# A graph-and-expert network on one core: every indirect gather without a largest index, value gathers and logits in another order

## The chip, the cores and the metric

The kernel runs on one core of a Trainium2 chip. The metric is the device time in microseconds (us) of one execution. TensorE is the matrix engine (PE in the profile, PEld its weight loads), VectorE is DVE, ScalarE is ACT, GpSimd is POOL and SyncE is SP; a q behind a name is that engine's queue of register and DMA-issuing instructions.

## The reference, cut to what matters

x is 4096 rows of 128 floats, adj a 4096 x 4096 matrix with a full diagonal and, off it, an entry with chance 0.000488, about two a row. Four layers follow each other:

```python
x = x + _L0_gnn_ref(_layernorm(x), adj, adj, ...)       # graph attention, 3 heads, and two GRU cells
x = x + _L0_ffn_ref(_layernorm(x)[None], ...)[0]         # 30 iterations
x = x + _L1_gnn_ref(_layernorm(x), adj, ...)             # adj @ (a polynomial layer)
x = x + _L1_ffn_ref(_layernorm(x)[None], ...)[0]         # 8 experts, top 2
# within the first:
node_support = node_adj_norm @ h
hp = (node_adj > 0) @ hW;  hm = (node_adj < 0) @ hW
e_plus = leaky_relu(concat([hp, hm], 1) @ a)[:, 0]
att = softmax(where(edge_adj > 0, e_plus[None, :], NEG_INF) ..., axis=1)
edge_support += att * edge_adj @ hW
```

## The kernel before, in words

The rows lie on 128 partitions in 32 tiles; four tiles are a quad, and there are 8 quads. The kernel finds where adj has entries and then works with gathered rows alone.

**Search** (`extract`). SyncE loads adj tile by tile (2 MB each) into three buffers (line 294); a buffer is free again once ScalarE has taken its signs (line 316). TensorE folds the signs into 512 bins (`fold`), VectorE picks the largest bins (`pick`, lines 353 to 356) and, quad by quad, turns them into indices: `decode` gives each row its first two entries (slots 0 and 1, "direct", line 419) and `resolve` the further ones, brought to a list of at most 128 "edges" a tile (slot 2, line 459). Each of the three slots of a tile is one indirect gather of 128 rows, so a quad has 12 of them. Beside the search, TensorE turns x and multiplies it into six logits a row (`turn_rows`, `logits`); VectorE writes normalised rows and logits into a table (`normal_rows`, `put_logits`), which SyncE stores to DRAM as t_rows. SyncE issues these stores and the adj loads from one queue. ScalarE takes the signs of the diagonal, read by a DMA of 4-byte elements (lines 325 to 329), before its first sign of adj.

GpSimd issues all gathers, in one written order. In the search, from the moment the table is stored: for each quad 8 direct gathers of g from t_rows, 4 edge gathers, and then some of the 96 value gathers, which fetch the cells of adj themselves (line 751). 36 of these lie in the search, 6 behind each of quads 1 to 6, and 8 more open the next block.

An absent entry has the index NODES, a row of zeros that every table has as row 4096, and a value index beyond the last cell; `bounds_check` is the largest index, and rows whose index is beyond it are skipped.

**Attention** (`attend`, a block of its own). TensorE waits for 12 weight loads (`w_in`, line 1302), then sums the logits of the last quad's neighbours (`neighbour_sums`, lines 730 to 733). VectorE forms e (line 1169), SyncE stores it (line 1083), and GpSimd gathers eg from it, 12 a quad and 12 value gathers behind each quad until they are used up (lines 1096 to 1104). VectorE works ahead by a quad: `to_rows(q)` (line 1194) needs slot 2, TensorE's `rows_of(q)` (line 1315) brings it to the rows, `shift(q)` (line 1201) makes the logits, `weigh(q)` needs the values. For each tile VectorE then spreads the weights (`spread_one`, line 1237), and TensorE multiplies: `sums` (line 1331), and `cells`, which ends with line 1358. All these orders are written out in the loops over t below.

The FFN, the polynomial layer and the experts follow in blocks of their own. The last gathers the rows yg with the same indices and multiplies them by the same values.

Of the kernel before, what the change touches and what calls it, by code (L numbers as in the profile page):

```python
# [43 lines left out]
FAR_VALUE = 2.0 ** 12  # L44
POOL_CONSTS = 12
EARLY_VALUES = 36
GAP_VALUES = 8
CHUNKS = 3
# [118 lines left out]
def extract(k, d):  # L167
# [7 lines left out]
    with st:  # L175
# [135 lines left out]
        def _(act):  # L311
# [16 lines left out]
            act.wait_ge(d_in, 16)  # L328
            nc.scalar.activation(diag_sign[:, :], k.dcol[:, :], ACT.Sign).then_inc(diag_signed, 1)
            for i in range(EARLY):  # L330
                sign(i)
                if i < EARLY - 1:
                    put_turned(2 * i + 2)
                    put_turned(2 * i + 3)
            for t in range(EARLY, TILES):
# [14 lines left out]
        def _(dve_):  # L350
# [18 lines left out]
            def decode(q):  # L369
# [35 lines left out]
                for j in range(QUAD):  # L405
# [13 lines left out]
                nc.vector.scalar_tensor_tensor(k.idx[:, ts, 0:2], k.key[:, ts, 0:2], -1.0, skip[:, :, 0:2],  # L419
                                               ALU.add, ALU.add).then_inc(direct_ready, 1)  # L420
                nc.vector.scalar_tensor_tensor(k.value_idx[:, ts, 0:2], skip[:, :, 0:2], FAR_VALUE, value_at[:, :, 0:2],
                                               ALU.mult, ALU.add)
# [22 lines left out]
            def resolve(q):  # L445
# [11 lines left out]
                nc.vector.scalar_tensor_tensor(k.value_idx[:, ts, 2], skip[:, :, 2], FAR_VALUE, value_at[:, :, 2],  # L457
                                               ALU.mult, ALU.add)
                nc.vector.scalar_tensor_tensor(k.idx[:, ts, 2], found[:, :], -1.0, skip[:, :, 2],
                                               ALU.add, ALU.add).then_inc(edge_ready, 1)  # L460
# [10 lines left out]
            nc.vector.memset(k.val[:, :, :], 0.0)  # L471
# [19 lines left out]
            for i in range(2):  # L491
                dve_.wait_ge(x_in[i], 16)
                layer_stats(k, dve_, link, x, stats_in, slice(i * TILES // 2, (i + 1) * TILES // 2))
                if i == 0:
                    dve_.wait_ge(folded, 1)
                    nc.vector.tensor_copy(wa[:, :], bank_a[:, 0:2 * HEADS]).then_inc(wa_put, 1)
            dve_.wait_ge(wa_averaged, 1)
            nc.vector.scalar_tensor_tensor(wa_c[:, :], bank_a[:, 8:8 + 2 * HEADS], -1.0 / C, wa[:, :],
                                           ALU.mult, ALU.add).then_inc(wa_centred, 1)
# [14 lines left out]
            for g in range(4):  # L514
                normal_rows(g)
            dve_.wait_ge(diag_signed, 1)
# [4 lines left out]
            for i in range(EARLY):  # L521
                put_logits(2 * i)
                put_logits(2 * i + 1)
                if i < 2:
                    normal_rows(2 * i + 4)
                    normal_rows(2 * i + 5)
                pick(i)
# [36 lines left out]
        def _(pe):  # L564
# [68 lines left out]
            pe.wait_ge(wa_centred, 1)  # L633
            for i in range(EARLY):
                logits(2 * i)
                logits(2 * i + 1)
                if i < EARLY - 1:
                    turn_rows(2 * i + 2)
                    turn_rows(2 * i + 3)
                fold(i)  # L640
# [26 lines left out]
        def _(pool):  # L667
# [37 lines left out]
            for q in range(QUADS):  # L705
# [12 lines left out]
                if q >= 1:  # L718
                    value_gathers(k, d, pool, range((q - 1) * EARLY_VALUES // (QUADS - 2),
                                                    min(q, QUADS - 2) * EARLY_VALUES // (QUADS - 2)))  # L720
# [27 lines left out]
def gather_value(k, d, t, n):  # L748

    cells = d["adj"].rearrange("i (j o) -> (i j) o", o=1)  # L750
    k.nc.gpsimd.indirect_dma_start(  # L751
        out=k.val[:, t, n:n + 1], out_offset=None, in_=cells,
        in_offset=bass.IndirectOffsetOnAxis(ap=k.value_idx[:, t, n:n + 1], axis=0),
        bounds_check=NODES * NODES - 1, oob_is_err=False).then_inc(k.val_in[t // QUAD % 2], 16)


def gather(nc, to, table, index):

    return nc.gpsimd.indirect_dma_start(  # L759
        out=to, out_offset=None, in_=table, in_offset=bass.IndirectOffsetOnAxis(ap=index, axis=0),  # L760
        bounds_check=NODES, oob_is_err=False)
# [247 lines left out]
def attend(k, d):  # L1009
# [8 lines left out]
    with st:  # L1018
# [51 lines left out]
        gathered = [k.sem(f"e_gathered{i}") for i in range(2)]  # L1070
        PAIRS = TILES // 2
        FIRST_VALUE, VALUES = EARLY_VALUES + GAP_VALUES, 12
# [19 lines left out]
        @block.gpsimd  # L1092
        def _(pool):
            value_gathers(k, d, pool, range(EARLY_VALUES, FIRST_VALUE))
            pool.wait_ge(stored, 16)
            for q in range(QUADS):
                if q >= 2:

                    pool.wait_ge(gathered[q % 2], QUAD_GATHERS * (q // 2))
                for t in range(q * QUAD, (q + 1) * QUAD):  # L1100
                    for n in range(CHUNKS):
                        gather(nc, eg[:, t, n, :], k.e_all, k.idx[:, t, n:n + 1]).then_inc(gathered[q % 2], 16)
                value_gathers(k, d, pool, range(min(FIRST_VALUE + q * VALUES, TILES * CHUNKS),
                                                min(FIRST_VALUE + (q + 1) * VALUES, TILES * CHUNKS)))
# [58 lines left out]
        def _(dve_):  # L1163
# [27 lines left out]
            def to_rows(q):  # L1191

                dve_.wait_ge(gathered[q % 2], QUAD_GATHERS * (q // 2 + 1))
# [3 lines left out]
            def shift(q):  # L1197
                ts = quad_of(q)
                dve_.wait_ge(rowed, q + 1)
# [101 lines left out]
        def _(pe):  # L1301
            pe.wait_ge(w_in, 16 * WEIGHTS)
            neighbour_sums(k, pe, QUADS - 1)
            dense.tensor(pe)
            for cell, whh in enumerate((whh_e, whh_n)):
# [1117 lines left out]
```

## Time and profile before

| | |
|---|---|
| device time, median of 3 runs | 1427.57 us (1426.92 to 1428.98) |
| the profiled execution | 1427.76 us, its span 1426.0 us |
| PE busy | 1148.0 us (81%) |
| DVE busy | 1061.7 us (74%) |
| POOL busy | 903.5 us (63%) |
| ACT busy | 787.4 us (55%) |
| mean granted clock of TensorE | 0.876 |

A busy share is an average over stages with different limits. In the timeline each row is one instruction or a run of equal ones: start, duration, engine, line, operation, output and inputs, and in brackets how long the engine stood before it and what released it. "issue" is time in which an engine waited for nothing that the profile shows.

### The profile page before, as it was taken

The page shows a single profiled execution, that of the slowest core. Times are in us where ns is not written, and L with a number is a line of the kernel's source. Part 1 is how long each engine was busy: PE and PEld are TensorE (multiplying, and loading weights), DVE is VectorE, ACT ScalarE, POOL GpSimd, SP SyncE. Part 2 cuts the span into 40 slices and gives each one's busy share as a digit, 9 for nine tenths or more (in the row PEclk, how much of TensorE's full clock was granted, in tenths as well). Part 3 has the DMA queues.
Part 4 walks back from the last instruction along what each step waited for, and adds up shares of the span by engine and source line. Part 5 has one row for each costly group of instructions (what it writes and reads, how often), then busy time and mean ns, then how long its engine had stood idle before and what let it go on. Part 6 is the DMA issues. An engine that isn't in the chain of part 4 may idle for free. (4 is left out here: it accounts for less than half of the span.)

```text
span 1426.0 us, 24582 instructions
## 1 busy us (share of the span) xinstructions
PE 1148.0 (81%) x5825; PEld 736.9 (52%) x5836; DVE 1061.7 (74%) x4652; ACT 787.4 (55%) x1519; POOL 903.5 (63%) x967
## 2 busy tenths in 40 slices
PE   4766863138899995199999999999959998199998
PEld 3323422124445553177777777777734444155555
DVE  6557664225666774899999999999958887488996
ACT  3656660003334432399999999999923333044443
POOL 3247777477777300499999999999932222766550
PEclk9867565558989998599999999999979999599999
DMA  8999981200000000000000000000000000211110
GB/s 297 406 357 375 402 321 41 62 2 5 9 12 9 12 8 22 2 2 0 0 0 0 0 0 0 0 0 0 0 31 16 15 15 1 82 49 49 42 49 15
DMA packets 37334, 96.49 MB, mean 68 GB/s; under 512 B 20706, under 2 KB 26895, under 8 KB 32786
## 3 DMA queue, kind: packets, MB, share of 16 engines
q1 hardware_dynamic: 14862, 80.45, 14.3%
q0 software_dynamic: 12288, 13.10, 4.4%
q10 hardware_dynamic: 10116, 2.16, 0.8%
q8 instruction: 27, 0.44, 0.1%
q14 instruction: 41, 0.34, 0.1%
HBM read 89.14 MB, written 6.54 MB: 67 GB/s over the span
## 5 line engine op out<-in xcount | busy, mean ns | idle before, releaser
L1758 PE MATMUL ffn_bank_z<-ffn_wc,ffn_turned 128*128 128x128 f32 x1920 | 278.9, 288 | 0.0
L1758 PEld LDWEIGHTS ffn_bank_z<-ffn_wc,ffn_turned 128*128 128x128 f32 x1920 | 233.1, 191 | 54.6 <-issue 54.6
L1724 POOL TENSOR_TENSOR ffn_rstd<-ffn_moments,minus_half 128x4 f32<-128x4 f32 x240 | 241.9, 1008 | 23.1 <-DVE ffn_moments L1706 18.4
L1697 DVE BATCH_NORM_STATS2 ffn_stats<-ffn_silu 128x6 f32<-128x128 f32 x960 | 199.6, 271 | 1.1 <-ACT ffn_silu L1663 1.1
L1731 POOL TENSOR_TENSOR ffn_scaled<-ffn_silu,ffn_rstd 128x384 f32<-128x384 f32 x240 | 198.9, 829 | 0.0
L1685 DVE SCALAR_TENSOR_TENSOR ffn_blend<-ffn_tanh,ffn_bank_z 128x512 f32<-128x512 f32 x232 | 159.6, 688 | 23.3 <-ACT ffn_tanh L1657 6.2
L1747 PE MATMUL ffn_bank_t<-ident,ffn_scaled 128*128 128x128 f32 x960 | 145.5, 275 | 25.7 <-POOL ffn_scaled L1731 25.7
L759 POOL DMA_INDIRECT g<-t_rows,idx x96 | 97.3, 1014 | 87.2 <-DMA t_rows<-row_to_edge 41.8
L1663 ACT ACTIVATE ffn_silu<-ffn_blend 128x512 f32<-128x512 f32 x240 | 151.2, 630 | 0.0
L1668 ACT ACTIVATE ffn_turned<-ffn_bank_t 128x512 f32<-128x512 f32 x240 | 143.4, 598 | 7.9 <-PE ffn_bank_t L1747 7.1
L316 ACT ACTIVATE signs<-adj_rows 128x4096 bf16<-128x4096 f32 x32 | 115.3, 3617 | 52.8 <-DMA adj_rows<-in_adj 52.8
L1657 ACT ACTIVATE ffn_tanh<-ffn_bank_z 128x512 f32<-128x512 f32 x232 | 137.7, 593 | 0.0
L1747 PEld LDWEIGHTS ffn_bank_t<-ident,ffn_scaled 128*128 128x128 f32 x960 | 113.9, 142 | 26.6 <-POOL ffn_scaled L1731 26.6
L759 POOL DMA_INDIRECT eg<-e_rows,idx x96 | 102.3, 1065 | 37.6 <-issue 37.6
L1909 DVE SCALAR_TENSOR_TENSOR poly_sums<-poly_bank_w,poly_node,poly_sums 128x128 f32<-128x128 f32 x384 | 102.3, 343 | 31.8 <-ACT poly_sums L1872 16.5
L759 POOL DMA_INDIRECT yg<-y_rows,idx x96 | 105.3, 1096 | 28.7 <-issue 28.7
L1939 PE MATMUL poly_bank_w<-poly_w,poly_ht 128*128 128x512 f32 x256 | 121.3, 619 | 0.0
L751 POOL DMA_INDIRECT val<-in_adj,value_idx x96 | 98.3, 1024 | 33.9 <-issue 27.7
L1331 PE MATMUL att_bank_s<-att_spread,g 128*128 128x512 f32 x192 | 97.2, 647 | 2.7 <-DVE att_spread L1237 2.7
L1675 ACT ACTIVATE ffn_scaled<-ffn_silu,ffn_rstd 128x128 f32<-128x128 f32 x240 | 97.1, 404 | 0.5 <-POOL ffn_rstd L1724 0.5
L1706 DVE BATCH_NORM_AGGREGATE ffn_moments<-ffn_stats 128x2 f32<-128x9 f32 x960 | 94.9, 162 | 0.4 <-DVE ffn_stats L1697 0.4
L599 PE MATMUL bank_w<-signs,digit_weight 128*128 128x512 bf16 x246 | 93.0, 538 | 2.2 <-issue 2.2
(333 smaller groups left out, 1907.5 us busy)
## 6 DMA issues: line engine op xcount, KB each, us to landing
adj_rows<-in_adj SPq DMA_DIRECT2D x32, 2048.0 KB, 13.5
x<-in_x SPq DMA_DIRECT2D x2, 1024.0 KB, 6.6
own_h<-t_rows SPq DMA_DIRECT2D x16, 128.0 KB, 2.2
y_rows<-y SPq DMA_DIRECT2D x4, 512.0 KB, 2.6
out<-x SPq DMA_DIRECT2D x8, 256.0 KB, 2.0
g<-t_rows,idx POOLq DMA_INDIRECT x96, 7.0
val<-in_adj,value_idx POOLq DMA_INDIRECT x96, 2.7
eg<-e_rows,idx POOLq DMA_INDIRECT x96
```

The costliest lines, as they stand in the source:

```text
L316: nc.scalar.activation(signs[t % SIGNS][:, :], a[t % BUFFERS][:, :], ACT.Sign).then_inc(signed, 1)
L759: return nc.gpsimd.indirect_dma_start(out=to, out_offset=None, in_=table, in_offset=bass.IndirectOffsetOnAxis(ap=index, axis=0), bounds_ch ...
L1657: nc.scalar.activation(tanh[j % 2][:, :, :], source(j, base), ACT.Tanh).then_inc(s_tanh, 1)
L1663: nc.scalar.activation(act_out[j % QUADS][:, :, :], blend[j % 2][:, :, :], ACT.Silu).then_inc(s_silu, 1)
L1668: nc.scalar.activation(turned_sb[j % 2][:, :], bank_t[j % 4][:, :], ACT.Copy).then_inc(s_copy, 1)
L1685: nc.vector.scalar_tensor_tensor(blend[j % 2][:, :, :], tanh[j % 2][:, :, :], 0.01, source(j, base), ALU.mult, ALU.add).then_inc(s_blend, 1)
L1697: ins = nc.vector.bn_stats(stats[j % 2][:, q, 0:6], act_out[j % QUADS][:, q, :])
L1724: nc.gpsimd.tensor_tensor(rstd[j % 4][:, :], moments[j % 4][:, :, 1], k.minus_half[:, 0:QUAD], ALU.pow).then_inc(s_rstd, 1)
L1731: nc.gpsimd.tensor_tensor(scaled[j % QUADS][:, 0:n, :], act_out[j % QUADS][:, 0:n, :], rstd[j % 4][:, 0:n].rearrange("p (q o) -> p q o", o ...
L1747: mm = nc.tensor.transpose(bank_t[j % 4][:, q * C:(q + 1) * C], scaled[j % QUADS][:, q, :], k.ident[:, :])
L1758: mm = nc.tensor.matmul(out, turned_sb[j % 2][:, q * C:(q + 1) * C], k.ffn_wc[:, :], start=False, stop=(q == QUAD - 1))
L1939: nc.tensor.matmul(bank_w[n][:, :], lhs, k.poly_w2[:, 4 * n:4 * n + 4, :], start=True, stop=True).then_inc(wide, 1)
```

## The change

It has four parts.

- No gather has a `bounds_check` any more. VectorE clamps the indices instead: row indices to at most NODES, value indices to between 0 and the last cell. For this `decode` and `resolve` each have one more linked instruction. A value index of an absent entry now points at some cell of adj, which is fetched; it is multiplied by a row of zeros. The memset of val goes.
- In the search the 36 value gathers lie 9 behind each of quads 1 to 4.
- The logits of the table come earlier: the product wa_centred is made between the two halves of the statistics, TensorE multiplies `logits(2i + 2)` and the next before `fold(i)`, VectorE puts them two groups earlier, and ScalarE waits for the diagonal after its first sign of adj.
- In the attention, TensorE waits for the weights behind the neighbour sums. GpSimd gathers three quads before any value, the edge slot of each quad first and on a semaphore of its own, and from quad 4 on each quad is followed by the values of one quad. `to_rows` waits for the edge slot alone, `shift` for the two direct ones.

```diff
 FAR_ROW = NODES + 1.0
-FAR_VALUE = 2.0 ** 12
+LAST_CELL = NODES * NODES - 1.0
 POOL_CONSTS = 12
...
 GAP_VALUES = 8
+VALUE_QUADS = 4
 CHUNKS = 3
...
             put_turned(1)
-            act.wait_ge(d_in, 16)
-            nc.scalar.activation(diag_sign[:, :], k.dcol[:, :], ACT.Sign).then_inc(diag_signed, 1)
             for i in range(EARLY):
...
                     put_turned(2 * i + 3)
+                if i == 0:
+                    act.wait_ge(d_in, 16)
+                    nc.scalar.activation(diag_sign[:, :], k.dcol[:, :], ACT.Sign).then_inc(diag_signed, 1)
             for t in range(EARLY, TILES):
...
                 link_c(nc.vector.tensor_scalar(here[:, :, :], k.key[:, ts, 2:ROW_SLOTS], 0.0, None, ALU.is_gt))
-                nc.vector.scalar_tensor_tensor(k.idx[:, ts, 0:2], k.key[:, ts, 0:2], -1.0, skip[:, :, 0:2],
-                                               ALU.add, ALU.add).then_inc(direct_ready, 1)
-                nc.vector.scalar_tensor_tensor(k.value_idx[:, ts, 0:2], skip[:, :, 0:2], FAR_VALUE, value_at[:, :, 0:2],
-                                               ALU.mult, ALU.add)
+                link_c(nc.vector.tensor_tensor(skip[:, :, 0:2], skip[:, :, 0:2], k.key[:, ts, 0:2], ALU.add))
+                nc.vector.tensor_scalar(k.idx[:, ts, 0:2], skip[:, :, 0:2], -1.0, float(NODES),
+                                        ALU.add, ALU.min).then_inc(direct_ready, 1)
+                nc.vector.tensor_scalar(k.value_idx[:, ts, 0:2], value_at[:, :, 0:2], 0.0, LAST_CELL, ALU.max, ALU.min)
...
                 link_c(nc.vector.tensor_scalar(skip[:, :, 2], found[:, :], 0.0, FAR_ROW, ALU.is_le, ALU.mult))
-                nc.vector.scalar_tensor_tensor(k.value_idx[:, ts, 2], skip[:, :, 2], FAR_VALUE, value_at[:, :, 2],
-                                               ALU.mult, ALU.add)
-                nc.vector.scalar_tensor_tensor(k.idx[:, ts, 2], found[:, :], -1.0, skip[:, :, 2],
-                                               ALU.add, ALU.add).then_inc(edge_ready, 1)
+                nc.vector.tensor_scalar(k.value_idx[:, ts, 2], value_at[:, :, 2], 0.0, LAST_CELL, ALU.max, ALU.min)
+                link_c(nc.vector.tensor_tensor(skip[:, :, 2], skip[:, :, 2], found[:, :], ALU.add))
+                nc.vector.tensor_scalar(k.idx[:, ts, 2], skip[:, :, 2], -1.0, float(NODES),
+                                        ALU.add, ALU.min).then_inc(edge_ready, 1)
                 nc.vector.tensor_tensor(k.hot[:, ts, :],
...
             nc.vector.memset(mask_o[:, :], 0x00800000)
-            nc.vector.memset(k.val[:, :, :], 0.0)
             dve_.wait_ge(made, 1)
...
                     nc.vector.tensor_copy(wa[:, :], bank_a[:, 0:2 * HEADS]).then_inc(wa_put, 1)
-            dve_.wait_ge(wa_averaged, 1)
-            nc.vector.scalar_tensor_tensor(wa_c[:, :], bank_a[:, 8:8 + 2 * HEADS], -1.0 / C, wa[:, :],
-                                           ALU.mult, ALU.add).then_inc(wa_centred, 1)
+                    dve_.wait_ge(wa_averaged, 1)
+                    nc.vector.scalar_tensor_tensor(wa_c[:, :], bank_a[:, 8:8 + 2 * HEADS], -1.0 / C, wa[:, :],
+                                                   ALU.mult, ALU.add).then_inc(wa_centred, 1)
...
                 normal_rows(g)
+                if g >= 2:
+                    put_logits(g - 2)
             dve_.wait_ge(diag_signed, 1)
...
             for i in range(EARLY):
-                put_logits(2 * i)
-                put_logits(2 * i + 1)
-                if i < 2:
-                    normal_rows(2 * i + 4)
-                    normal_rows(2 * i + 5)
+                if i < EARLY - 1:
+                    if i < 2:
+                        normal_rows(2 * i + 4)
+                        normal_rows(2 * i + 5)
+                    put_logits(2 * i + 2)
+                    put_logits(2 * i + 3)
                 pick(i)
...
             pe.wait_ge(wa_centred, 1)
+            logits(0)
+            logits(1)
+            turn_rows(2)
+            turn_rows(3)
             for i in range(EARLY):
-                logits(2 * i)
-                logits(2 * i + 1)
                 if i < EARLY - 1:
-                    turn_rows(2 * i + 2)
-                    turn_rows(2 * i + 3)
+                    logits(2 * i + 2)
+                    logits(2 * i + 3)
+                if i < EARLY - 2:
+                    turn_rows(2 * i + 4)
+                    turn_rows(2 * i + 5)
                 fold(i)
...
                 if q >= 1:
-                    value_gathers(k, d, pool, range((q - 1) * EARLY_VALUES // (QUADS - 2),
-                                                    min(q, QUADS - 2) * EARLY_VALUES // (QUADS - 2)))
+                    value_gathers(k, d, pool, range(min(q - 1, VALUE_QUADS) * EARLY_VALUES // VALUE_QUADS,
+                                                    min(q, VALUE_QUADS) * EARLY_VALUES // VALUE_QUADS))
...
         out=k.val[:, t, n:n + 1], out_offset=None, in_=cells,
-        in_offset=bass.IndirectOffsetOnAxis(ap=k.value_idx[:, t, n:n + 1], axis=0),
-        bounds_check=NODES * NODES - 1, oob_is_err=False).then_inc(k.val_in[t // QUAD % 2], 16)
+        in_offset=bass.IndirectOffsetOnAxis(ap=k.value_idx[:, t, n:n + 1], axis=0)).then_inc(k.val_in[t // QUAD % 2], 16)
...
     return nc.gpsimd.indirect_dma_start(
-        out=to, out_offset=None, in_=table, in_offset=bass.IndirectOffsetOnAxis(ap=index, axis=0),
-        bounds_check=NODES, oob_is_err=False)
+        out=to, out_offset=None, in_=table, in_offset=bass.IndirectOffsetOnAxis(ap=index, axis=0))
...
         gathered = [k.sem(f"e_gathered{i}") for i in range(2)]
+        edge_gathered = [k.sem(f"e_edge_gathered{i}") for i in range(2)]
         PAIRS = TILES // 2
-        FIRST_VALUE, VALUES = EARLY_VALUES + GAP_VALUES, 12
+        FIRST_VALUE = EARLY_VALUES + GAP_VALUES
         WEIGHTS = 12
...
             pool.wait_ge(stored, 16)
-            for q in range(QUADS):
+
+            def fetch(q):
+                ts = range(q * QUAD, (q + 1) * QUAD)
                 if q >= 2:
-                    pool.wait_ge(gathered[q % 2], QUAD_GATHERS * (q // 2))
-                for t in range(q * QUAD, (q + 1) * QUAD):
-                    for n in range(CHUNKS):
+                    pool.wait_ge(edge_gathered[q % 2], 16 * QUAD * (q // 2))
+                    pool.wait_ge(gathered[q % 2], 32 * QUAD * (q // 2))
+                for t in ts:
+                    gather(nc, eg[:, t, 2, :], k.e_all, k.idx[:, t, 2:3]).then_inc(edge_gathered[q % 2], 16)
+                for t in ts:
+                    for n in range(2):
                         gather(nc, eg[:, t, n, :], k.e_all, k.idx[:, t, n:n + 1]).then_inc(gathered[q % 2], 16)
-                value_gathers(k, d, pool, range(min(FIRST_VALUE + q * VALUES, TILES * CHUNKS),
-                                                min(FIRST_VALUE + (q + 1) * VALUES, TILES * CHUNKS)))
+
+            values = [FIRST_VALUE] + [QUAD * CHUNKS * (v + 1) for v in range(3, QUADS)]
+            fetch(0)
+            fetch(1)
+            fetch(2)
+            value_gathers(k, d, pool, range(values[0], values[1]))
+            fetch(3)
+            for q in range(4, QUADS):
+                fetch(q)
+                value_gathers(k, d, pool, range(values[q - 3], values[q - 2]))
...
-                dve_.wait_ge(gathered[q % 2], QUAD_GATHERS * (q // 2 + 1))
+                dve_.wait_ge(edge_gathered[q % 2], 16 * QUAD * (q // 2 + 1))
                 nc.vector.tensor_tensor(e_spill[:, :, :, :], over_heads(k.mask[:, quad_of(q), :], SPILL),
...
                 ts = quad_of(q)
+                dve_.wait_ge(gathered[q % 2], 32 * QUAD * (q // 2 + 1))
                 dve_.wait_ge(rowed, q + 1)
...
         def _(pe):
-            pe.wait_ge(w_in, 16 * WEIGHTS)
             neighbour_sums(k, pe, QUADS - 1)
             dense.tensor(pe)
+            pe.wait_ge(w_in, 16 * WEIGHTS)
             for cell, whh in enumerate((whh_e, whh_n)):
...
```

## Rows read from the trace of the kernel before

**Rows 1.** Windows: us, then PE, PEld, DVE, ACT, POOL busy (x), PEclk, DMA share, GB/s.

```profile
240.00:260.00 20.00, 0.00 (x0) 0.00 (x0) 0.39 (x2) 0.00 (x0) 11.66 (x13) 0.50 0.27 40
...
500.00:550.00 50.00, 49.88 (x193) 27.33 (x192) 37.09 (x90) 18.29 (x41) 0.00 (x0) 1.00 0.03 8
```

**Rows 2.** Timeline of POOL in the search: start us, us, what [idle before <-releaser].

```profile
104.05 1.00 POOL L759 DMA_INDIRECT g<-t_rows,idx  x1 [7.58 <-DVE idx L459]
...
128.90 1.00 POOL L759 DMA_INDIRECT g<-t_rows,idx  x1 [1.67 <-DVE idx L459]
...
250.86 1.00 POOL L759 DMA_INDIRECT g<-t_rows,idx  x1 [0.30 <-issue]
```

**Rows 3.** Groups by form on POOL: 100:252, then 275:477.

```profile
L759 POOL DMA_INDIRECT g<-t_rows,idx x76 | 76.4, 1005 | 32.0 <-issue 22.8 <-DVE idx L459 9.2
...
L751 POOL DMA_INDIRECT val<-in_adj,value_idx x36 | 36.0, 1000 | 11.0 <-issue 9.7 <-DVE idx L419 1.2
...
L759 POOL DMA_INDIRECT eg<-e_rows,idx x96 | 102.3, 1065 | 37.6 <-issue 37.6
...
L751 POOL DMA_INDIRECT val<-in_adj,value_idx x52 | 54.3, 1044 | 15.8 <-issue 15.8
```

**Rows 4.** ACT and SP at the start (timeline), then windows there.

```profile
26.23 0.23 ACT L329 ACTIVATE diagonal_sign<-dcol 128x32 f32<-128x32 f32 x1 [16.31 <-DMA dcol<-in_adj]
...
29.99 0.36 SPq L294 DMA_DIRECT2D adj_rows<-in_adj  x1
...
24.00:27.00 3.00, 0.00 (x0) 0.00 (x0) 0.51 (x1) 0.77 (x2) 0.00 (x0) 1.00 0.37 2
27.00:30.00 3.00, 0.00 (x0) 0.00 (x0) 2.42 (x11) 3.00 (x2) 0.00 (x0) 1.00 0.25 91
30.00:33.00 3.00, 2.76 (x6) 0.97 (x8) 0.00 (x0) 3.00 (x3) 0.00 (x0) 1.00 0.65 213
```

**Rows 5.** Timeline between search and attention, all engines.

```profile
265.97 1.00 POOL L751 DMA_INDIRECT val<-in_adj,value_idx  x1 [0.30 <-issue]
...
268.78 1.05 PE L730 MATMUL bank_six<-g,ident 128*128 128x24 f32 x4 [31.50 <-DMA att_new_bias_rows<-in_bih_n]
...
271.55 0.36 DVE L1169 COPY e<-bank_six 128x192 f32<-128x192 f32 x1 [14.30 <-PE bank_six L733]
...
273.04 0.33 SPq L1083 DMA_DIRECT2D e_rows<-e_pack  x1
...
275.62 1.00 POOL L759 DMA_INDIRECT eg<-e_rows,idx  x1 [8.65 <-issue]
```

**Rows 6.** Timeline of DVE, first quad of the attention.

```profile
292.75 0.34 DVE L1194 TENSOR_TENSOR e_spill<-edge_slot,eg 128x168 f32<-128x168 f32 x1 [13.45 <-DMA eg<-e_rows,idx]
295.18 0.18 DVE L1201 TENSOR_TENSOR logit<-eg,far 128x24 f32<-128x24 f32 x1 [2.09 <-PE att_bank_e L1315]
```

**Rows 7.** Timeline of PE in the attention.

```profile
302.73 4.79 PE L1331 MATMUL att_bank_s<-att_spread,g 128*128 128x512 f32 x6 [2.68 <-DVE att_spread L1237]
...
325.14 1.94 PE L1315 MATMUL att_bank_e<-e_spill,edge_to_row 128*128 128x42 f32 x8 [13.97 <-DVE e_spill L1194]
...
454.15 0.98 PE L1315 MATMUL att_bank_e<-e_spill,edge_to_row 128*128 128x42 f32 x8
...
481.61 0.98 PE L1315 MATMUL att_bank_e<-e_spill,edge_to_row 128*128 128x42 f32 x8
...
549.35 2.74 PE L1331 MATMUL att_bank_s<-att_spread,g 128*128 128x512 f32 x6
...
554.94 0.81 PE L1358 MATMUL att_bank_g<-att_wih_n,att_support_t 128*128 128x384 f32 x2
```

**Rows 8.** Line 759's yg gathers (ns min/median/max), one in the timeline, a piece of the chain.

```profile
L759 POOL DMA_INDIRECT yg<-y_rows,idx x96: 996/1007/1795, 1215.3 to 1382.3; - x96
...
1215.27 1.12 POOL L759 DMA_INDIRECT yg<-y_rows,idx  x1 [0.58 <-issue]
...
1216.09 0.03 POOLq L759
```

## The prediction

> **What bounds the kernel now.** I read the page first and took from it that no engine is the bound of the whole: GpSimd, VectorE, ScalarE and TensorE lead in different stages. The windows by stage come next. They show, behind the search, a hole in which TensorE does nothing at all and its granted clock is 0.50, and late in the attention TensorE busy throughout at 1.00 [rows 1]. The timeline of GpSimd explains the hole. From the gather at 104.05, the first edge gather of quad 1, which waited for VectorE's index, to the last at 250.86 GpSimd is never free but for one wait of 1.67 us [rows 2]. Each gather takes 1.00 us and is followed by 0.30 us of "issue": a pitch of about 1.305 us [rows 2, 3]. So the end of the search is set by when that gather may start and by the pitch of the 111 that follow it. VectorE is through with the search at 240, before the last gather (the window from 240 holds two of its instructions, 0.39 us) [rows 1].
>
> After the search the chain is: TensorE's last neighbour sums, queued behind the wait for all twelve weight loads, start at 268.78; VectorE copies them at 271.55; SyncE stores e at 273.04; GpSimd, idle for 8.65 us, starts the eg gathers at 275.62 [rows 5]. Then the attention: VectorE can spread quad 0 only once all its 12 gathers are there (292.75), and TensorE must turn them before the logits at 295.18 [rows 6]; the first sums start at 302.73, and the next tile starts 22 us later, after TensorE has stood 13.97 us because quad 1's gathers are queued behind 12 value gathers [rows 7]. The stages behind (FFN, polynomial, experts) use the same indices but not the edited orders.
>
> **The start of the search.** At the start ScalarE stands 16.31 us for the diagonal's 4-byte loads, and its first sign comes after that; the next adj load, which needs the first sign, is issued at 29.99 [rows 4]. In the three windows from 24 to 33 the DMA engines are busy 0.37, 0.25 and 0.65 of 3 us each: 3 x (0.63 + 0.75 + 0.35) = 5.2 us idle [rows 4]. With the wait moved behind the first sign and logits 0 and 1 put early, that load can be issued while the third is still moving, so these 5.2 us come back; from there the loads are the pace until the end of the search. The clamps add two small linked VectorE instructions a quad. The nearest such row, a 128x24 one, takes 0.18 us [rows 6]; VectorE waits for TensorE ahead of most of them, so I charge 0.5 us in all to the first index that counts. Net: the gather of 104.05 starts 4.7 us earlier, at 99.3. From both sides: nothing gained, if the diagonal lands no sooner and everything stays behind it, and 6 us.
>
> **GpSimd's order in the search.** 36 value gathers stay in the search, 9 behind each of quads 1 to 4 in place of 6 behind each of 1 to 6. The number is the same, so the stretch is too, but for its waits: the row at 128.90 waited 1.67 us for an index, a wait that three more value gathers (3.9 us) cover [rows 2]. 111 pitches of 1.305 are 144.9 us; 99.3 + 144.9 = 244.2 against 250.86. **Search: -6.6 us.**
>
> **The start of the attention.** The wait for weights moves behind the neighbour sums, which can then start with the block, at about 257. With the spans of before: 2.77 us to the copy, 1.49 to the store, 2.58 to the next gather [rows 5], e is there at 263.8. The 8 value gathers of the gap are still running then: the last starts at 265.97 and takes 1.30 with its issue [rows 5], so the first eg gather is at 267.3, not 275.6: -8.3 us. A margin of 3.4 us covers the store sharing the DMA engines with the weights; without it the gain shrinks one for one. The edge gathers of a quad now go first, on a semaphore of their own. So quad 0's rows are turned while its 8 direct gathers run, and the logits start where the spread did, 295.18 - 292.75 = 2.4 us sooner [rows 6]. VectorE's bias work, which still waits for the weights, takes the freed time between the store of e and the first gathers to land. **Attention's start: -10.7 us.**
>
> **The stalls in the attention.** Undisturbed, a quad takes 481.61 - 454.15 = 27.46 us [rows 7]. All eight are 219.7; less the two 0.98 us pieces of quad 0 that lie before the first sums, plus 4.79 - 2.74 = 2.05 for the first sums at the low clock [rows 7], 219.8. The stretch from 302.73 to 554.94 + 0.81 is 253.0 us [rows 7]. If no gather is late the difference, 33.2 us, is gained. Are they late? The new queue is three quads of gathers, 4 values, quad 3, then for each quad its 12 gathers and its 12 values. In the frame in which the first eg gather is at 267.3 and the first sums at 292.0, at a pitch of (102.3 + 54.3)/148 + 0.30 = 1.36 us [rows 3] and 2.8 us to land (quad 0's last gather began near 275.62 + 11 x 1.305 = 290.0, and its reader at 292.75 [rows 5, 6]): quad 1's edges (16th gather) land at 290.5; quad 7's edges (128th) at 442.8, needed at 292.0 + 6 x 27.46 = 456.8; its direct ones (136th) at 454, needed some 6 us after that; its values (148th) at 470, needed around 478. All are in time, the last two by 8 us. **Stalls: -33.2 us.**
>
> **The indices.** The largest index goes from all 384 gathers. No gather of this kernel is without one, so no row has its price. The register move that goes with it takes 0.03 us and lies at 1216.09, inside the gather that is busy from 1215.27 for 1.12 us [rows 8]: it is covered, and its going gives nothing. What GpSimd spends comparing 128 indices is unseen. One hint: value gathers, which had rows beyond the largest index to skip, take as long as g gathers, which had none (1000 and 1005 ns) [rows 3], so the skipping is free either way, and the cells now fetched in place of skipped ones cost GpSimd nothing. Bounds: from below the cost of a whole issue elsewhere, 0.33 us on SyncE [rows 5], 0.7 less a gather; from above the slowest gather, 1.795 [rows 8], 0.8 more. I take no change, nearest to these equal rows. Behind the attention only the first 12 yg gathers would lie on the path. The memset that goes is one small instruction in front of a wait for x: nothing. The clamps also run beside the gathers; g gathers average 1005 ns and eg gathers 1065, beside a denser VectorE [rows 3], and 32 clamping instructions are too few to move that.
>
> The Trainium skill (SBUF — State Buffer) has a rule against such clamps: VectorE in a two-port mode holds the port pair that GpSimd needs to write descriptors, and the other then blocks for the whole instruction. By the 0.18 us row, 32 of them would block GpSimd for at most 5.8 us, all in the search, and the time would be 1383; the gathers that run longer in the attention [rows 3] lean the same way. The sum does without it.
>
> **The sum.** The profiled execution took 1427.76 us around a span of 1426.0, 0.2 above the median of 1427.57. 1427.76 - 6.6 - 10.7 - 33.2 = 1377.3; on the median about **1377 us**. This kernel's runs spread by 0.15%, so 0.2% (2.9 us) is what a measurement can tell from no change.
>
> **Rivals.**
> 1. *The gathers become cheaper without a largest index.* For: nothing shows what the comparison costs. Against: the equal 1000 and 1005 ns. At 0.2 us less, the search would gain 111 x 0.2 = 22 us were GpSimd the only bound; but VectorE's end at 240, now about 235, caps it: some 10 us. The gap's 8 gathers give 1.6, quad 0's 12 give 2.4, the first 12 of yg 2.4: together 16, so 1361 us. By 0.7 less it would be near 1350, since the cap holds.
> 2. *The attention does not reach 219.8 us*, since the clock falls in the unbroken stretch or since the gathers come late after all. For: VectorE is denser beside them, and the margin is 8 us over 136 gathers, 0.06 each. Against: 500 to 550 us, with TensorE busy 49.88 of 50, was granted 1.00 [rows 1]. Losing two thirds of the 33 gives 1399 us. The start giving only half, by a late store of e, belongs here at 1382.
> 3. *Slower: a gather costs more unchecked*, one mechanism in the queue of GpSimd. A surplus of x us costs 111x in the search, 20x at the start, 12x at yg and 147x, less the 8 us of margin, in the attention: 290x - 8 eats the 50.5 us from x = 0.20 on. At 0.3 the time would be 1377 + 79 = 1456 us. For it only the upper bound above; against it the value gathers' equal price.
> 4. *The reordering does nothing*, because the waits named are not what releases GpSimd. Then 1427, and no change. The rows at 275.62 and 325.14 name them [rows 5, 7], so this is nearly excluded.
>
> **How the numbers follow.** Forecast 0.52, cheaper gathers 0.28, attention or start short 0.15, dearer gathers 0.04, nothing 0.01. The forecast's own range is 1369 to 1386: the start's bounds, and 3 us on the stalls. The range of 8 in 10 takes in the cheaper gathers down to 0.6 us less and the mild end of the short attention: 1352 to 1391. Faster 0.95, no change 0.02, slower 0.03 (part of the dearer gathers still ends ahead).
>
> **What would show it.** In the profile after: the adj load of line 294 issued well ahead of 29.99 and no DMA hole from 24 to 33; the last g gather near 244; no wait of GpSimd ahead of the first eg gather; one wait for eg at quad 0 and none later; first sums to last product in 220 us; the gathers' mean at 1.00 us and their pitch at 1.305, or not. The prediction is wrong if the mean of a gather moves by more than 0.03 us, if VectorE still waits for eg past quad 0, or if the clock in the attention is below 0.95.

## The result, and the profile after

The kernel after the change takes 1374.5 us (median of 4 runs, 1372.4 to 1378.7), the one before 1427.2 us in the same session (4 runs): a ratio of 0.963, 95% interval 0.961 to 0.966, or -52.7 us. The prediction was 1377. The profiled execution of after took 1378.69 us around a span of 1377.0, 49.1 us less than the one of before.

The granted TensorE clock has a mean of 0.885 (before 0.876). GpSimd is busy 883.7 us, TensorE 1143.9, VectorE 1065.5.

The groups of gathers on GpSimd, 100 to 247 us and then 262 to 456; the fields behind the bar are busy us, mean ns, and what ended the idle time. They answer to [rows 3].

```profile
L767 POOL DMA_INDIRECT g<-t_rows,idx x76 | 73.3, 965 | 33.8 <-issue 22.2 <-DVE idx L461 7.4 <-DVE idx L422 4.2
L760 POOL DMA_INDIRECT val<-in_adj,value_idx x36 | 34.6, 961 | 11.0 <-issue 11.0
...
L767 POOL DMA_INDIRECT eg<-e_rows,idx x96 | 96.1, 1001 | 29.3 <-issue 28.9 <-DMA eg<-e_rows,idx 0.3
L760 POOL DMA_INDIRECT val<-in_adj,value_idx x53 | 52.3, 987 | 16.2 <-issue 16.2
```

Each group's mean fell by 0.04 to 0.06 us. The undisturbed gather takes 0.94 where it took 1.00, the issue behind it still 0.30; so its pitch is 1.25 us in place of 1.305. A few longer gathers keep the mean above that.

GpSimd's timeline in the search and behind it, against [rows 2, 5]:

```profile
99.62 1.14 POOL L767 DMA_INDIRECT g<-t_rows,idx  x1 [5.81 <-DVE idx L461]
...
222.45 1.14 POOL L767 DMA_INDIRECT g<-t_rows,idx  x1 [1.58 <-DVE idx L461]
...
231.51 0.99 POOL L767 DMA_INDIRECT g<-t_rows,idx  x1 [4.18 <-DVE idx L422]
...
245.59 0.94 POOL L767 DMA_INDIRECT g<-t_rows,idx  x1 [0.30 <-issue]
252.45 0.94 POOL L760 DMA_INDIRECT val<-in_adj,value_idx  x1 [5.91 <-POOLq L176]
...
261.36 0.94 POOL L760 DMA_INDIRECT val<-in_adj,value_idx  x1 [0.30 <-issue]
262.61 0.94 POOL L767 DMA_INDIRECT eg<-e_rows,idx  x1 [0.30 <-issue]
```

The first edge gather of quad 1 and the last gather are 4.4 and 5.3 us earlier. Two waits for an index, late in the search, are new (before had none there). The eg gathers follow the gap's value gathers without a wait, 13.0 us earlier than before; the 8.65 us wait is gone.

The start, against [rows 4]: ScalarE, SyncE, then windows (us; PE, PEld, DVE, ACT, POOL busy; PEclk, DMA share, GB/s).

```profile
15.09 3.62 ACT L317 ACTIVATE signs<-adj_rows 128x4096 bf16<-128x4096 f32 x1 [5.17 <-DMA adj_rows<-in_adj]
...
32.56 0.23 ACT L336 ACTIVATE diagonal_sign<-dcol 128x32 f32<-128x32 f32 x1 [12.45 <-DMA dcol<-in_adj]
...
21.63 0.45 SPq L295 DMA_DIRECT2D adj_rows<-in_adj  x1
22.35 13.65 SPq L305 DMA_DIRECT2D t_rows<-edge_to_row  x2
36.32 0.33 SPq L295 DMA_DIRECT2D adj_rows<-in_adj  x1
...
24.00:27.00 3.00, 3.00 (x14) 2.41 (x13) 0.00 (x0) 0.00 (x0) 0.00 (x0) 1.00 1.16 361
27.00:30.00 3.00, 2.40 (x8) 0.88 (x8) 0.00 (x0) 0.00 (x0) 0.00 (x0) 1.00 1.01 404
30.00:33.00 3.00, 0.00 (x0) 0.00 (x0) 0.18 (x1) 0.44 (x2) 0.00 (x0) 0.83 0.37 119
33.00:36.00 3.00, 0.21 (x1) 0.10 (x1) 3.00 (x13) 3.00 (x1) 0.00 (x0) 0.50 0.00 0
36.00:39.00 3.00, 2.17 (x11) 2.17 (x11) 3.00 (x12) 3.00 (x4) 0.00 (x0) 0.50 0.82 255
```

The first sign is 11 us earlier and the fourth adj load 8.4 us earlier, as intended, and the old hole from 24 to 30 is filled. But the diagonal's sign now comes at 32.56 in place of 26.23, and SyncE stands in front of a table store from 22.35 to 36.00. The hole is at 30 to 37 instead, and no smaller: 3 x (0.63 + 1.00 + 0.18) = 5.4 us idle, before 5.2.

Between search and attention and in the attention (TensorE and VectorE), against [rows 5, 6, 7]:

```profile
251.96 1.02 PE L739 MATMUL bank_six<-g,ident 128*128 128x24 f32 x4 [12.19 <-PEq L176]
...
267.58 1.65 PE L1328 MATMUL att_bank_g<-att_whh_e,ones 128*128 128x384 f32 x2 [12.92 <-DMA att_new_bias_rows<-in_bih_n]
...
286.87 5.06 PE L1353 MATMUL att_bank_s<-att_spread,g 128*128 128x512 f32 x6 [2.68 <-DVE att_spread L1259]
...
295.43 0.98 PE L1337 MATMUL att_bank_e<-e_spill,edge_to_row 128*128 128x42 f32 x8
...
322.89 0.98 PE L1337 MATMUL att_bank_e<-e_spill,edge_to_row 128*128 128x42 f32 x8
...
506.04 0.81 PE L1380 MATMUL att_bank_g<-att_wih_n,att_support_t 128*128 128x384 f32 x2
...
275.35 0.32 DVE L1215 TENSOR_TENSOR e_spill<-edge_slot,eg 128x168 f32<-128x168 f32 x1
279.27 0.23 DVE L1223 TENSOR_TENSOR logit<-eg,far 128x24 f32<-128x24 f32 x1 [3.61 <-DMA eg<-e_rows,idx]
...
480.00:500.00 20.00, 20.00 (x74) 10.55 (x73) 14.72 (x34) 6.45 (x16) 0.00 (x0) 1.00 0.03 7
```

The wait for the weights ends at 267.58 and no neighbour sum stands behind it. The spill products of quads 1 and 2 (295.43 and 322.89, exactly 27.46 apart, the predicted period) have no wait, where quad 1 had waited 13.97. From the first sums to the end of the last product it is 506.85 - 286.87 = 220.0 us in place of 253.0. TensorE is busy throughout, at clock 1.00 from 300 on (the stretch from 286 to 300 was granted 0.81).

### The profile page after: what moved, and what is told of

It reads as the page before. It is cut to its first block and busy times, and to the rows that moved or that the text cites. A ratio compares the mean times of both kernels' runs of the same rounds, so it can differ in the third digit from the quotient of the medians.

```text
span 1377.0 us, 24227 instructions
## 1 busy us (share of the span) xinstructions
PE 1143.9 (83%) x5826; PEld 736.8 (54%) x5836; DVE 1065.5 (77%) x4667; ACT 787.6 (57%) x1519; POOL 883.7 (64%) x967
## 2 busy tenths in 40 slices
DMA packets 37331, 96.46 MB, mean 70 GB/s; under 512 B 20706, under 2 KB 26895, under 8 KB 32786
## 5 line engine op out<-in xcount | busy, mean ns | idle before, releaser
L767 POOL DMA_INDIRECT g<-t_rows,idx x96 | 92.7, 965 | 86.8 <-DVE idx L422 49.1
L767 POOL DMA_INDIRECT yg<-y_rows,idx x96 | 101.3, 1055 | 28.6 <-issue 28.6
L760 POOL DMA_INDIRECT val<-in_adj,value_idx x96 | 93.7, 976 | 34.9 <-issue 29.0
L767 POOL DMA_INDIRECT eg<-e_rows,idx x96 | 96.1, 1001 | 29.3 <-issue 28.9
L1777 PE MATMUL ffn_bank_z<-ffn_bias,ones_bf 3*128 3x512 bf16 x240 | 92.8, 386 | 0.0
```

The source lines that it names most:

```text
L767: return nc.gpsimd.indirect_dma_start(out=to, out_offset=None, in_=table, in_offset=bass.IndirectOffsetOnAxis(ap=index, axis=0))
```

## The experiments

Every ratio is to the kernel before, timed on the same chip in the same session. The median of before was 1427.4 to 1431.0 us in these sessions, so runs of different sessions (r_after_again, e1, e6, e7; e2 to e5; e8 to e10; e11) are better compared by ratio than by time. Changes of a microsecond or two are near the limit: the median of after, run again, lay 1.5 us from its first, and its single runs spread by 11 us. Line numbers shift by a few from kernel to kernel.

**The kernel after, again.** 

> The changed kernel again, unedited, for its spread on the same chip as the three beside it, and for the rate of its loads in a second profile. If the rate of 372 GB/s is of this kernel it comes again; if it varies, the middle of the search runs near 400 and the time is near 1372 instead of the 1378.7 of the profiled execution.

 1375.97 us, ratio 0.963 (0.960 to 0.966). The loads ran at 374 GB/s from 120 to 160 us and at 394 from 160 to 200, where after had 372 and 371: the first number came again, the second did not. The last sign came 2.4 us earlier than in after, at 209.09.

**e1, the largest index back.**

```diff
-in_offset=bass.IndirectOffsetOnAxis(ap=index, axis=0))
+in_offset=bass.IndirectOffsetOnAxis(ap=index, axis=0), bounds_check=NODES, oob_is_err=False)
```

(and on the value gathers; the clamps stay). 

> The changed kernel with a largest index back on all 384 gathers; the clamps stay. Theory A (the comparison with the largest index is what each gather lost, 1.000 to 0.944 us, and the search is by now bound elsewhere at its end): the gathers' median returns to 1.00 us; the last gather of g hardly moves (111 x 0.056 = 6 us more, of which the 5.8 us of waits for indices swallow nearly all), the attention starts 20 x 0.056 = 1.1 us later, the last layer 0.7 us; in all 1.5 to 3 us above the changed kernel, about 1377. Rival B (the gathers are shorter for another reason, such as the clamped indices or where they run): they stay at 0.944 and the time stays at 1374.5. Rival C (every gather saved counts in full): 111 + 20 + 12 gathers x 0.056 = 8 us more, 1382.

1380.7 us, ratio 0.965 (0.963 to 0.967): 4.7 us above the repeat of after, with overlapping intervals, so the size is loose. The gathers from 95 to 252 us, first of e1, then (second fence) of the repeat:

```profile
L768 POOL DMA_INDIRECT g<-t_rows,idx x76 | 78.1, 1027 | 32.3 <-issue 21.3 <-DVE idx L461 8.8 <-DVE idx L422 2.2
```

```profile
L767 POOL DMA_INDIRECT g<-t_rows,idx x76 | 72.4, 953 | 33.2 <-issue 22.6 <-DVE idx L461 7.0 <-DVE idx L422 3.6
```

The same clamps are in both, and the shortest and median gather went back to 991 and 997 ns. So the limit itself costs 0.055 us a gather, and its removal, not the clamps, is what shortened them. The effect on the time lies between theory A's 1.5 to 3 us and rival C's 8. The profile can't say where it arose: the last gather came at 250.38 (243.17 in the repeat), but the last sign had also come later, at 215.01 (209.09), behind slower loads.

**e2, the limit gone and the clamps in, with every order of before.** 

> The kernel before, with the largest index gone from all gathers and the indices clamped; every order as before. Theory A (each gather 0.056 us shorter, and GpSimd is what this kernel waits for): 111 gathers of the search give 6.2 us, the gap and quad 0 1.1, quad 1's stall 1.3, the three later stalls 24 x 0.056 each, 4.0, and yg 0.7: 13 us faster than before, against some 4 us that the same edit is worth in the changed kernel. Rival B (the edit is worth what it is worth there, whatever the order): 4 to 5 us faster.

```diff
 in the kernel before:
-bounds_check=NODES, oob_is_err=False)
+)
```

1418.3 us, ratio 0.993 (0.990 to 0.996), -9.6 us: nearer to the first theory. But its profile does not show the 6.2 us that this theory gave the search. The last sign came at 217.22 (before 210.12), the gathers waited for an index six times, and the last gather began at 255.78 (before 250.86). The first line is the last gather of the search, the second the first eg gather:

```profile
255.78 0.94 POOL L759 DMA_INDIRECT g<-t_rows,idx  x1 [0.30 <-issue]
...
279.59 1.01 POOL L759 DMA_INDIRECT eg<-e_rows,idx  x1 [8.25 <-DMA e_rows<-e_pack]
```

In this trace all of the gain lies behind the search. Its e_spill waits, as VectorE's summary of that tile gives them (us, times), are 44.4 in 5 where before has 49.5 in 5:

```profile
  DMA eg<-e_rows,idx: 44.4, 5
```

**e3, the attention's order alone** (the edited `fetch`, its semaphore for the edges, the weights' wait behind the neighbour sums). 

> The kernel before, with the attention's part of the change alone: the weights' wait behind the neighbour sums, GpSimd's new order, the edge slot on its own semaphore. Theory A: first sums 10.7 us sooner, the stretch from them to the last product 253.0 to 219.8 us, together 44 us faster than before. Rival B (with gathers of 1.00 us quad 7 comes late): one or more waits of VectorE for eg after quad 0, and 5 us or more less than that.

```diff
-pe.wait_ge(w_in, 16 * WEIGHTS)
 ... neighbour sums ...
+pe.wait_ge(w_in, 16 * WEIGHTS)
```

1387.9 us, ratio 0.973 (0.971 to 0.976), -39.9 us. With gathers of 997 ns VectorE waits for eg only within quad 0:

```profile
L1218 DVE TENSOR_TENSOR logit<-eg,far 128x24 f32<-128x24 f32 x8 | 1.4, 176 | 5.0 <-DMA eg<-e_rows,idx 5.0
```

First sums 292.84, last product begun at 511.34: 219.3 us. So the full 33 us come from the order of the queue and need no cheaper gather.

**e4, the search's orders alone** (value gathers 9 a quad, logits 0 and 1 early, the diagonal's wait behind the first sign). 

> The kernel before, with the search's part alone: the logits and the diagonal's wait in the new order, 36 value gathers behind quads 1 to 4. Theory A (GpSimd is busy from quad 1's edges on, and these come 2 to 4 us sooner): 2 to 5 us faster, of which 1.7 from the wait now covered. Rival B (the prediction's 6.6 us): the gathers of g end at 244. Rival C: nothing, within 1 us.

 1422.7 us, ratio 0.996 (0.995 to 0.998), -5.2 us, though its profile shows the hole moved as in after, the last gather at 250.34 and the first eg gather at 275.56 (before 250.86 and 275.62). The profiled execution, 1427.33 us, was the slowest of its 12; where the 5.2 us of the median arise is not shown. The three parts, -9.6, -39.9 and -5.2, add to -54.7; the whole gave -52.7.

**e7, after without the reordering of logits and diagonal.** 

> The changed kernel with the logits, wa_centred and the diagonal's wait ordered as before. Theory A (the new order only moves the hole in the DMA from 24-33 us to 30-37 us, since SyncE's next load stands behind a store that needs the diagonal): the time is within 2 us of the changed kernel. Rival B (the new order brought the 4.7 us that the prediction gave it): 4 to 5 us slower, 1379.

```diff
+act.wait_ge(d_in, 16)
+nc.scalar.activation(diag_sign[:, :], k.dcol[:, :], ACT.Sign)...
 for i in range(EARLY):
     sign(i)
```

1376.25 us, ratio 0.962 (0.959 to 0.964), against 1375.97: the reordering is worth nothing that can be measured.

**e6, the value gathers with their limit and their skipped cells back** (the row gathers stay without). 

> The changed kernel, but value gathers have a largest index and skip absent cells as before, the indices are made by the instructions of before (no clamps), and val is cleared; row gathers stay without a largest index. Theory A: the loads of adj, slower in the changed kernel's middle (372 against 402 GB/s from 120 to 160 us), are slowed by the absent cells that are now fetched; here the rate returns to 400 and the last index comes 3 to 5 us sooner: 1370 or less. Rival B (the rate varies from run to run, or follows the denser gathers): the rate stays, and the time is within 2 us of the changed kernel; the 36 value gathers of the search are back at 1.00 us and the row gathers at 0.944.

 1376.8 us, ratio 0.962 (0.960 to 0.965), 0.8 above the repeat. Fetching the cells that used to be skipped costs nothing that shows. The loads ran at 392 and 403 GB/s in the two stretches, as theory A wanted, but e7, which fetches every cell, has 391 and 403, and the time did not fall to 1370. This kernel has no clamps at all. The row gathers' median is 0.944 us all the same. The first edge gather of quad 1, of e6 and then of e1, which has every clamp and the limit:

```profile
101.37 1.15 POOL L769 DMA_INDIRECT g<-t_rows,idx  x1 [7.39 <-DVE idx L461]
```

```profile
101.35 0.99 POOL L768 DMA_INDIRECT g<-t_rows,idx  x1 [7.57 <-DVE idx L461]
```

**e5, the diagonal's wait behind the third sign.** 

> The changed kernel, with ScalarE's wait for the diagonal behind the third sign instead of the first, and VectorE's diagonal rows behind the third and fourth put_logits. Theory A (the hole at 30-37 us is there because the fourth load stands behind a store that waits for the diagonal): the loads go on, the diagonal lands still later, the hole shrinks by 3 to 5 us and the last index comes 3 us sooner; 2 to 3 us faster than the changed kernel. Rival B: the 4-byte reads land only once the big loads pause, so the hole only moves again: same time.

```diff
-if i == 0:
+if i == 2:
     act.wait_ge(d_in, 16)
```

(VectorE's `diag_rows` goes with it.) 1380.0 us, ratio 0.968 (0.966 to 0.971): no gain, and slower than after if anything. The diagonal's sign of e5 and the windows around it:

```profile
38.27 0.23 ACT L333 ACTIVATE diagonal_sign<-dcol 128x32 f32<-128x32 f32 x1 [8.10 <-DMA dcol<-in_adj]
...
33.00:36.00 3.00, 0.00 (x0) 0.00 (x0) 0.00 (x0) 0.00 (x0) 0.00 (x0) 0.50 1.02 432
36.00:39.00 3.00, 0.00 (x0) 0.00 (x0) 0.47 (x1) 0.23 (x1) 0.00 (x0) 0.50 0.36 98
39.00:42.00 3.00, 2.72 (x14) 2.72 (x14) 2.69 (x9) 0.00 (x0) 0.00 (x0) 0.50 0.02 5
```

Two signs ran meanwhile and two more loads went out, so the engines stayed full up to 36. The diagonal then came 5.7 us later still, and the hole with it.

**e8, SyncE's loads one place ahead of its stores.** 

> The kernel after, with one change in SyncE's queue: every adj load of the search stands one place earlier, the first of them (the fourth adj tile) ahead of the first table store. ScalarE's order is that of after. Theory A (the hole follows the diagonal): the fifth load needs the second sign, which ScalarE does only behind the diagonal, so the fourth load is issued a few us sooner, near 16, the diagonal shares the engines with it still longer, and the second sign stays near 32: the hole of 30 to 37 stays or grows, and the time is that of after, 1376, within 2 us. Theory B (the store in the queue is what costs): the fifth load goes out at 33 in place of 36, the hole shrinks by 3 us and the last g gather comes 2 to 3 us earlier: 1373.

```diff
+load(BUFFERS)
 for g in range(QUADS):
     if g % 2 == 1:
-        load(g // 2 + BUFFERS)
+        load(g // 2 + BUFFERS + 1)
```

1374.4 us, ratio 0.963 (0.960 to 0.967). The diagonal's sign is at 31.57 and the hole from 30 to 36: it is not the store that makes it.

**e9 and e10, the same with the diagonal behind the third sign, one and two places ahead.** 

> The kernel of e5 (ScalarE's wait for the diagonal behind the third sign) with every adj load in SyncE's queue one place earlier. The fourth and the fifth load can both be issued by 20 us. Theory A (the 4-byte reads of the diagonal land only when the large loads pause): the diagonal lands still later than e5's 38.3, near 42, the hole only moves once more, and the time is that of e5, 1378 to 1380. Theory B (the hole came from the stores that stood ahead of the loads): the diagonal lands at 32 to 38 with the engines busy through, the 5 us of the hole come back, and the time is 1371.

 

> As e9, but every adj load two places earlier, so that the fourth, fifth and sixth load go out by about 27 us, behind the first three signs. Theory A: the diagonal lands near 46 us, later work that waits for it (the binned sums of the first tiles) comes later too, and the time is 1378 to 1384. Theory B: no hole before 45 us and 1370 or less.

 1382.7 us, ratio 0.968 (0.964 to 0.971), and 1383.9 us, ratio 0.969 (0.966 to 0.973), where after has 0.963 (0.960 to 0.966): e10 is slower than after, and e9 in all likelihood. In e9 the diagonal's sign is at 43.41 and from 42 to 48 the DMA share is 0.07 and 0.03. In e10 it is at 42.98, not at the 46 that the first theory gave, since no seventh load could go out before it.

**e11, the second and third adj load only when the diagonal is there.** 

> The kernel after, with one wait added in SyncE's queue: the second and third adj load go out only once the diagonal has landed, so that its 4-byte reads share the engines with x and the first adj tile alone. Theory A (the reads land some 3 us after the large loads ahead of them are through, so the hole is a fixed price wherever it stands): the diagonal lands near 18 us, the DMA engines have a hole of 3 to 5 us between 14 and 20 and none at 30 to 37, the first g gather comes 0 to 3 us earlier, and the time is that of after, 1374 to 1377. Theory B (the diagonal only needs to be early, and what follows it then runs without a hole): the diagonal lands by 12 us under the first adj tile, there is no hole at all, and the time is 1369 to 1371, which would be the fastest version.

```diff
 for t in range(BUFFERS):
+    if t == 1:
+        sp.wait_ge(d_in, 16)
     sp.dma_start(a[t][:, :], rows[t]).then_inc(loaded[t], 16)
```

1374.4 us, ratio 0.961 (0.958 to 0.964): within the interval of after, so no better version is shown. Its windows:

```profile
12.00:15.00 3.00, 2.49 (x12) 2.31 (x12) 1.70 (x10) 0.00 (x0) 2.61 (x2) 1.00 1.01 200
15.00:18.00 3.00, 3.00 (x15) 3.00 (x16) 2.90 (x17) 2.71 (x1) 0.28 (x1) 1.00 0.35 71
18.00:21.00 3.00, 1.11 (x7) 0.74 (x5) 3.00 (x14) 1.99 (x4) 3.00 (x2) 1.00 0.86 366
```

The hole is at 13 to 19, some 2.4 us idle by the DMA share (theory A had said 3 to 5), and none comes after it. The profile's DMA part gives the diagonal's time from issue to landing (last field, us). The rows are of e11, of before, of after, of e5 and of e9, in this order, with 1, 3, 4, 5 and 6 adj tiles issued ahead of its landing:

```profile
dcol<-in_adj ACTq DMA_DIRECT2D x1, 16.0 KB, 15.5
```

```profile
dcol<-in_adj ACTq DMA_DIRECT2D x1, 16.0 KB, 25.4
```

```profile
dcol<-in_adj ACTq DMA_DIRECT2D x1, 16.0 KB, 31.7
```

```profile
dcol<-in_adj ACTq DMA_DIRECT2D x1, 16.0 KB, 37.4
```

```profile
dcol<-in_adj ACTq DMA_DIRECT2D x1, 16.0 KB, 42.6
```

Each tile of 2 MB adds 5.0 to 6.3 us, near the 5.2 us in which it is moved at some 400 GB/s. e8 and e10, with 4 and 6 tiles ahead, have 30.7 and 42.1. So in all seven kernels the 16 KB of the diagonal landed some 1 to 3 us after the large loads sent ahead of them were through.

## Why the prediction was right, and which of its steps missed

- **Search, -6.6 us; measured -5.3, with two of its terms wrong and the third met in part by luck.** The timeline splits the 5.3 us. The counted gather came 4.4 us earlier (forecast 4.7). The waits for an index behind it grew from 1.67 us to 1.58 + 4.18 = 5.76, so 4.1 were lost where 1.7 had been forecast as gained. The 111 pitches, waits left out, took 140.2 us in place of 145.1, so 4.9 came from cheaper gathers, forecast at nothing.
- **"These 5.2 us come back" failed.** The step took the landing of the diagonal as fixed and the hole as caused by ScalarE's wait. The runs put this in its place: the loads sent meanwhile delay the landing (25.4 us in before, 31.7 in after, 37.4 in e5, 42.6 in e9), so the hole moves with it, and taking the whole reordering out changes nothing (e7). That the counted gather came at 99.62, near the 99.3 of the sum, is in part luck. The first g gather of all did not move (62.72, before 62.21), and in the kernels with the old order of the start the counted one is at 104.05 (before), 102.97 (e2), 101.09 (e3) and 101.79 (e7), a spread of 3 us.
- **Which limit ends the search.** Rival 1 said that something else would cap cheaper gathers, and put it at VectorE's end. In most of these traces it is the adj loads. Where the last sign comes at 209 us or later and GpSimd then waits for the last direct indices, the last gather without a limit follows that sign by 32 to 34 us: 211.53 and 245.59 in after, 209.09 and 243.17 in its repeat, 209.15 and 243.54 in e8, 218.98 and 252.55 in e9, 210.31 and 243.98 in e11, 210.80 and 243.05 in e5. Where there is no such wait, the queue of GpSimd decides: 206.67 and 243.75 in e7, 214.69 and 249.65 in e10, whose counted gather had come late. So e11's first gather, 5 us earlier (57.6 against 62.7), gained nothing. The two limits lie within some 2 us of each other in after.
- **The attention's start, -10.7 us; measured -10.6** (first sums -15.9, less the search's 5.3). Its first term was 1 us too large: the last gather to the gap's first took 6.9 us in place of 6.0, less 0.4 for eight shorter gathers, so eg came 7.7 and not 8.3 us nearer. Its second, -2.4 for the edges first, was 2.9. The store of e was ready in time: the first eg gather stood for nothing but its issue.
- **The stalls, -33.2 us; measured -33.0**, and -33.7 in e3 at the old price of a gather. 220.0 us against 219.8, clock 1.00 from 300 on, no wait for eg behind quad 0. Rival 2 is refuted.
- **The indices, 0 between -0.7 and +0.8 a gather; measured -0.055 in the median.** "I take no change" failed, and by the prediction's own sign of being wrong, a mean that moves by more than 0.03 us: the four means moved by 0.04 to 0.06. The equal prices of gathers with and without skipped rows showed that skipping is free, not that the check is (with a limit, a value gather has a median of 0.997 us in e6, which skips, and in e1, which does not). Rival 1's mechanism exists at a quarter of the 0.2 us it was worked out at. The limit was worth some 4.7 us on the new orders (e1) and 9.6 on the old (e2), where gathers of five quads were still waited for in the attention. (At 0.7 less a gather, rival 1's own terms give 10 + 32 x 0.7 = 32 us, so 1345 and not 1350, and at 0.6 less 1348; the range's lower end of 1352 stood for 0.47 less.) Rival 3 has the wrong sign, and rival 4 is refuted by e3.
- **The lock.** The sum without a lock was right, and the 5.8 us on top of it did not come: the median gather beside the clamps is 0.944 us, and e1, with the same clamps and the limit, has 0.997. The Trainium skill (SBUF — State Buffer, Who interferes with whom) states that a VectorE instruction that holds the shared port pair blocks GpSimd for its whole length. Some gathers just behind an index take 1.14 us (99.62, 222.45), 0.2 more than the others. These do not go with the clamps: e6, without any clamp, has one of 1.15 in that place, and e1, with all of them, 0.99. What makes them longer stays open.
- **The total.** -6.6 - 10.7 - 33.2 = -50.5; the attention ended 48.9 earlier and the whole profiled execution 49.1. On the medians it is -52.7. The 43.9 us of the attention were forecast by the right mechanism. The search's figure owes much to luck: the 5.2 us of the hole did not come back and the waits grew, and 4.9 us of cheaper gathers, charged at nothing, made up for it.

## What to carry to other kernels

Where a queue feeds a stage in another order than it is used, count what stands ahead of each need: the 33 us in the attention came out of that count to 0.2. Do not price a gap in the DMA engines as gained before asking what its end waits for; in these runs a small strided read issued beside large loads ended with the last of them, and sending more loads postponed it. When GpSimd's queue is the limit, an index limit on an indirect gather is worth removing, here 0.055 us each, up to the point where the next limit, here the loads, stands.

## What the runs showed of the hardware

- An undisturbed indirect gather of 128 rows is 0.94 us of GpSimd without a largest index and 1.00 us with one, both with 0.30 us of issue behind it, for 4-byte cells and for rows alike, skipped or fetched.
- The diagonal, 4096 elements of 4 bytes, took from 15.5 to 42.6 us from issue to landing, by the number of large loads sent ahead of its landing (1 to 6). The Trainium skill (DMA: Bandwidth & Descriptors, Rules for kernel authors) says that a strided last dimension becomes one descriptor per element. The profile counts 20706 packets under 512 B in after, among which there is room for those 4096; no row counts them apart.
- The adj loads ran at 354 (e1) to 403 GB/s (e6, e7) in the 40 us from 160 to 200, with the same loads in all. The last sign came at 215.01 in e1 and at 206.67 in e7, 8 us apart. Even after and its repeat differ, 371 and 394. This is not explained; it limits what a difference of 3 us can tell in this kernel.
